# Attention and FFN layer on one core: VectorE's diagonal correction moved between the two row maxima of a half

### What is the reference?

```python
# x: (32, 512, 256), 16 heads of 16 channels
def reference(x, qkv_w, proj_w, proj_b, slopes, W, b, V_r, C):
    x = x + attn(layernorm(x))
    x = x + ffn(layernorm(x))
    return x

def attn(x):
    q, k, v = split_heads(x @ qkv_w.T)
    q = q * cos + rotate_half(q) * sin
    k = k * cos + rotate_half(k) * sin
    a = einsum('bhqd,bhkd->bhqk', q, k) * SCALE
    a = a + minimum(pos_k - pos_q, 0) * slopes * MAX_BIAS
    return merge_heads(softmax(a) @ v) @ proj_w.T + proj_b

def ffn(x):
    return x @ W.T + b + (x @ V_r) @ C.T
```

### Which lines change?

In each half, VectorE's program has `diagonal_bias` after the first row maximum and ahead of the second. Before, it stood behind both maxima and behind whatever else the half holds. The operations, their operands and the waits inside them are the same, and so are the programs of the other engines.

```diff
                 for half in range(2):
                     if n is not None:
                         row_maximum(n, 2 * half)
+                    if nt is not None:
+                        diagonal_bias(nt, half)
+                    if n is not None:
                         row_maximum(n, 2 * half + 1)
                     now = 2 * slot + half
                     b, _ = due(now, RECIPROCAL_HALF)
...
                         b = complete_at(now, *FFN[u])
                         if b is not None:
                             add_linear("ffn", b, u, y, y, x1_biased, y_done)
-                    if nt is not None:
-                        diagonal_bias(nt, half)
```

### Where does the old version spend its time?

The page is one execution under the profiler, slowest core; times in us unless marked ns, Lnnn a source line. Parts: engine busy times, 40 slices in busy tenths (PEclk is TensorE's granted clock), DMA queues, the critical chain, the costliest instruction groups (busy, mean ns, idle before and its releaser), DMA issues.

```text
span 2063.1 us, 78189 instructions
## 1 busy us (share of the span) xinstructions
PE 2022.0 (98%) x31664; PEld 1149.0 (56%) x31664; DVE 1892.5 (92%) x5430; ACT 1523.1 (74%) x2548; POOL 1307.1 (63%) x1096
## 2 busy tenths in 40 slices
PE   6999999999999999999999999999999999999997
PEld 3455555555555555555555555555555555555554
DVE  6899999999999999999999999999999999999983
ACT  2478777787777787777777777777877777777663
POOL 4557666667666667666677666676766676766522
PEclk9999999999999999999999999999999999999999
DMA  5343443444344444334444344444444344343421
GB/s 145 108 122 102 125 119 108 119 135 121 105 118 109 123 132 122 111 109 118 117 127 129 105 116 119 108 127 130 108 118 124 98 128 138 101 122 107 110 65 38
DMA packets 177765, 236.55 MB, mean 115 GB/s; under 512 B 30348, under 2 KB 115708, under 8 KB 177404
## 3 DMA queue, kind: packets, MB, share of 16 engines
q1 hardware_dynamic: 164400, 226.33, 39.0%
q10 hardware_dynamic: 13004, 5.23, 0.9%
HBM read 53.48 MB, written 18.86 MB: 35 GB/s over the span
## 4 chain that ended last, share of the span: by engine, by line
PE 89%; DVE 4%; issue 2%; ACT 1%; POOL 0%; DMA 0%; SPq 0%; DVEq 0%; POOLq 0%
PE ps_s L479 30%; PE ps_o L502 21%; PE ps_misc L454 17%; PE ps_misc L441 13%; PE ps_misc L428 3%; PE ps_t L489 3%; DVE junk L738 2%; PE ps_misc L512 2%; DVE attn_t L764 1%; ACT pt L1001 0%; DVE ps_t L748 0%; DVE row_max L738 0%; PE ps_t L678 0%; PE ps_t L638 0%; PE ps_s L551 0%
## 5 line engine op out<-in xcount | busy, mean ns | idle before, releaser
L738 DVE CUSTOM_DVE_ANT_1 junk<-ps_s,alibi 128x512 bf16<-128x512 f32 x1972 | 1283.6, 688 | 108.7 <-PE ps_s L479 85.8
L1001 ACT ACTIVATE pt<-ps_t 128x1024 f32<-128x1024 f32 x1024 | 1048.8, 1025 | 413.4 <-DVE ps_t L748 406.5
L489 PE MATMUL ps_t<-at 64*128 64x512 f32 x2048 | 763.8, 452 | 4.6 <-ACT pt L1001 4.3
L479 PE MATMUL ps_s<-at 64*128 64x512 f32 x2004 | 760.1, 456 | 3.5 <-DVE row_max L738 2.7
L502 PE MATMUL ps_o<-pt,v_one 128*17 128x128 f32 x16384 | 638.8, 273 | 0.2
L502 PEld LDWEIGHTS ps_o<-pt,v_one 128*17 128x17 f32 x16384 | 443.6, 98 | 193.4 <-issue 45.9
L748 DVE SCALAR_TENSOR_TENSOR ps_t<-behind,slope,ps_t 128x256 f32<-128x256 f32 x1024 | 492.0, 481 | 15.7 <-PE ps_t L489 15.6
L479 PEld LDWEIGHTS ps_s<-at 64*128 64x128 f32 x2004 | 334.1, 184 | 249.0 <-issue 117.1
L489 PEld LDWEIGHTS ps_t<-at 64*128 64x128 f32 x2048 | 338.9, 184 | 16.7 <-ACT pt L1001 12.5
L1170 POOL TENSOR_TENSOR halves<-rope_a,swapped 128x512 fp32r<-128x512 f32 x126 | 159.6, 1289 | 254.4 <-DMA swapped<-rope_b 254.4
L441 PE MATMUL ps_misc<-xt,wqkv_t 128*32 128x256 f32 x4096 | 308.0, 391 | 3.0 <-DVE ps_o L801 1.1
(11 more groups left out here) (120 smaller groups left out, 1770.6 us busy)
## 6 DMA issues: line engine op xcount, KB each, us to landing
at<-halves SPq DMA_DIRECT2D x192, 512.0 KB, 3.9
swapped<-rope_b SPq DMA_DIRECT2D x256, 128.0 KB, 2.4
x_in<-in_L_attn_x_dram SPq DMA_DIRECT2D x32, 512.0 KB, 5.6
num<-o_sb SPq DMA_DIRECT2D x512, 32.0 KB, 2.3
spread<-recip_dram SPq DMA_DIRECT2D x127, 128.0 KB
x_res<-in_L_attn_x_dram SPq DMA_DIRECT2D x31, 512.0 KB, 4.3
out_dram<-y SPq DMA_DIRECT2D x31, 512.0 KB, 3.3
at<-turned SPq DMA_DIRECT2D x60, 64.0 KB
```

The source lines that it names most:

```text
L479: pe.matmul(scores_bank(n, t), operand(n, 0)[:, t * P:(t + 1) * P], operand(n, 1), start=True, stop=True).then_inc(s_done, 1)
L489: pe.matmul(ps_t[:, j, :], operand(n, 1)[:, j * P:(j + 1) * P], operand(n, 0), start=True, stop=True).then_inc(t_done, 1)
L738: dve.tensor_tensor_reduce(unused, scores_bank(n, t), table, 1.0, LOWEST, ALU.add, ALU.max, row_max[:, hb % 2, t, hh:hh + 1]).then_inc(max ...
L1001: act.activation(pt[:, h % 2, 2 * pair:2 * pair + 2, :], ps_t[:, 2 * pair:2 * pair + 2, :], ACT.Exp).then_inc(exp_done, 1)
```

### How fast was the old version?

| | |
|---|---|
| time, median of 3 | 2064.39 us (2062.08 to 2064.6) |
| profiled execution | 2064.41 us, span 2063.1 us |
| mean granted TensorE clock | 0.997 |
| busy: TensorE (PE) | 2022.0 us, 98% |
| busy: VectorE (DVE) | 1892.5 us, 92% |
| busy: ScalarE (ACT) | 1523.1 us, 74% |
| busy: GpSimd (POOL) | 1307.1 us, 63% |
| chain that ended last | PE 89%, DVE 4%, issue 2%, ACT 1% |
| row maxima, L738 | 1972, 688 ns each |
| diagonals, L748 | 1024, 481 ns each |
| idle of TensorE ahead of the transposed scores' matmuls, L489 | 4.6 us in all |
| idle of ScalarE ahead of the exponentials, L1001 | 413.4 us in all, most of it behind L748 |

### What was predicted before the run?

The prediction took TensorE to bound the kernel, with VectorE close behind. It summed 2.6 us for one-quarter halves and 1.9 for other operations to 4.5 us a batch, 144 us over 32: 2205 us, range 2145 to 2255.

### What happened to the run time?

Change in run time: +6.7%.

The changed kernel took 2203.09 us (median; 2200.76 to 2205.84) against 2064.49 us, a ratio of 1.0669 (95% interval 1.0652 to 1.0686): 139 us, or 6.7%, slower.

The account below looks back on a forecast made before the run.

Parts of the forecast that it names:

- Direction and bound: TensorE, on 89% of the chain, bounds the kernel; s1 starts just after M1 ends, without slack; slower with chance 0.95.
- the diagonals' step: On VectorE, the diagonals ahead of the second row maximum make that maximum end later by about 0.44 us.
- The loop for one-quarter halves: In halves with one projection quarter, second maximum, transposed matmul, diagonals, second maximum: 1.85 us against 1.77, 0.15 a half.
- the first half of each stretch: The first one-quarter half in each of a batch's three stretches waits about 0.4 us on TensorE's path.
- VectorE's other operations: In seven two-quarter halves, four additions cost 0.3 us each, divisions with the waiting projection 0.6, the reciprocal 0.1: 1.9 us.
- The way to the other side: ScalarE's exponentials start about 0.6 us sooner, releasing buffers for TensorE; VectorE's idle time absorbs the later maximum: about 2060 us; faster 0.02.

### Why was the prediction right?

The prediction forecast 2205 us (2145 to 2255), slower with a chance of 0.95; the changed kernel took 2203.09 us against 2064.49 us before. The sum was 4.5 us a batch and the measured one is 4.64, but its terms were off both ways and made up for each other: that the total came out within 2 us is luck. The direction, and the wait that it comes from, are not. (4.64 us is the loss of a batch in the middle of the run; 139 us is 30 times that, as the first and the last of the 32 batches lose less.)

**The main cause.** A score matmul may start only when the row maximum two blocks before it has emptied one of the two score banks. With the diagonals ahead of the second maximum, that maximum ends 0.39 us later. The path first score matmul (0.65 us to its maximum) - first maximum (0.61) - diagonals (0.39) - second maximum and its release (0.75) - second score matmul of the next half, and its way to the first of the half after (1.44) takes 3.84 us for two halves. Without the diagonals it is 3.45, and two short halves took 1.69 + 1.75 = 3.44 us in the kernel before. The loop was already as long as the halves, there was no slack, and each such pair pays the whole step: halves of 1.69 and 1.75 us became 1.71 and 2.12. This happens at nine places of a batch, 3.25 of 4.64 us. A second score matmul over 0.4 us behind the first is found 337 times instead of 34. That the lateness of the second maximum makes the cost is borne out by three runs, read in a stretch of seven short halves that holds no division: it took 12.13 us before and 13.31 with the change; 13.37 with the diagonals between the maxima in only the first half of each head's slot, 13.26 in only the second half; and 13.59 with a fill of 485 ns in the place of the diagonals, which waits for no matmul.

**Direction and bound, right.** The prediction read from the trace that the second maximum ended only 0.06 us before the matmul that waits for it, though TensorE was on 89% of the chain. It took the diagonals' step as 0.44 us; in the row it read, the next maximum was waiting for its score matmul, started 0.64 us before, and the step is 0.39. VectorE's low share of the chain (4%) did not mean slack: the loop through both engines was as long as the halves themselves.

**The loop for one-quarter halves, mis-sized in its path.** The prediction took the loop to be the second maximum - transposed matmul - diagonals - second maximum, 1.85 us a half (its steps add up to 1.83), against 1.77 measured, and counted 0.4 us for the first half of each stretch and 0.15 for each later one, 2.6 us. The 0.15 was about twice the difference of 0.08. The diagonals' wait for the transposed block is small: 22.5 us of VectorE's idle time in the whole run, against 15.7 before. The loop that binds goes through TensorE's other products and takes 3.84 us for two halves, 1.92 each; it shows as 0.34 to 0.39 us at every second half and next to nothing between. In halves with one quarter that is 2.2 us a batch.

**Halves with a transposition, missed.** They last about 1.8 us, short enough for the same loop; the prediction gave them nothing. They bring the stalls in halves 2, 18 and 20, 1.05 us a batch.

**VectorE's other operations, over-sized.** The prediction gave 1.9 us: 0.3 for each of four additions, 0.6 for the divisions, 0.1 for the reciprocal. The half of the reciprocal grew by 0.02. An addition that ends later empties the misc bank later and costs 0.23 us, 0.93 for four. With only this part of the change (the diagonals behind both maxima but ahead of the additions) the kernel took 2090.07 us against 2063.58, 0.94 us a batch; there, too, the four cost 0.93, and what else changed (0.21 more in the half in which the projection waits for the second division, 0.15 less in another) nearly cancels. With the change that half grew by only 0.05 us; the second division itself got shorter, 0.69 us on average against 0.95, as it fell into a better place beside GpSimd, and that gives back 0.26 of the 0.39 us by which it comes later.

**The way to the other side.** Exponentials released sooner did come: ScalarE's idle time ahead of them fell from 413.4 to 259.6 us. It gave nothing, since TensorE waited only 4.6 us for them before.

**What stays open.** Of the 4.64 us, 0.46 are spread over nineteen halves and were not followed up. The kernel with the fill in the diagonals' place was 247 us slower than the one before, and those with half of the change 189 and 181 us, all more than the 139 of the whole change. They also had longer divisions (1.35 to 1.65 us on average against 0.81), and two of them stretches at the lower level of TensorE's clock, so their totals are not a measure of the position alone.

### What carries over to other kernels?

Two engines that hand two banks back and forth form a loop; add up its steps over as many halves as it takes to come back to the same engine, and compare it with the time of those halves. Where the two are equal, an operation put ahead of the one that frees a bank costs its step each time round (here 0.39 us), and in a loop over two halves, as here, putting it there every second time costs the same. An operation that others wait for least belongs behind all that free a bank; here that was the diagonals, whose reader had 413.4 us of idle time to give.

### What did the runs show of the hardware?

In these runs a division on VectorE, with both inputs in SBUF, and a GpSimd operation on SBUF held each other up. A division of 0.69 us took 2.10 us and ended 0.55 us after GpSimd's operation of 1.89 us; when the division came first, GpSimd's operation took 2.37 us. Moved by a fraction of a microsecond, such an operation changed the time of a kernel by 45 us, so that with the diagonals moved in second halves only it was slower (2243.64 us) than with all of them moved (2203.09 us). The Trainium skill, in SBUF — State Buffer, section "SBUF: two separate sides", says that a VectorE operation with two SBUF inputs and a GpSimd operation that reads SBUF share a pair of ports that is locked for the whole of an instruction, so that the one that comes later waits. By that rule the trace agrees, in both orders. The diagonals have one input in PSUM and kept to 481 to 485 ns on average in every arrangement.

With the diagonals moved in first halves only, TensorE stood idle for 0.91 and 0.67 us behind such long divisions, and in 21 of 27 batches its granted clock then fell to 1.2 GHz: 16 matmuls of the projection took 1.93 us there and 1.07 at 2.4 GHz, and the three halves around them 10.03 us on average where it fell and 8.72 where it did not.
